# Two transformer layers with experts on one core: pieces of experts and a copy in other places, and idle products ahead of four waits

**Profile.** The page is one execution under the profiler, slowest core; times in us unless marked ns, Lnnn a source line. Parts: engine busy times, 40 slices in busy tenths (PEclk is TensorE's granted clock), DMA queues, the critical chain, the costliest instruction groups (busy, mean ns, idle before and its releaser), DMA issues.

```text
span 957.1 us, 22298 instructions
## 1 busy us (share of the span) xinstructions
PE 857.0 (90%) x9090; PEld 534.5 (56%) x9208; DVE 539.1 (56%) x1373; ACT 462.6 (48%) x842; POOL 171.2 (18%) x327
## 2 busy tenths in 40 slices
PE   3389689899999999899998999999999999999797
PEld 1135366666555656657554556656555566666555
DVE  4382336674686445683777254765668354675344
ACT  1235167653326567653315657754324647755221
POOL 3000264101000245301100045401100026500100
PEclk9799599999999999999999999999999999999799
DMA  7500010000500021000410011000220002000000
GB/s 248 173 2 10 10 47 3 2 3 7 62 1 2 1 51 26 3 2 3 54 14 2 2 38 38 3 2 2 35 34 1 2 16 51 2 3 1 1 1 12
DMA packets 22741, 23.28 MB, mean 24 GB/s; under 512 B 5232, under 2 KB 21488, under 8 KB 22128
## 3 DMA queue, kind: packets, MB, share of 16 engines
q1 hardware_dynamic: 20192, 19.42, 9.2%
q10 hardware_dynamic: 2448, 2.43, 0.9%
HBM read 9.26 MB, written 1.05 MB: 11 GB/s over the span
## 4 chain that ended last, share of the span: by engine, by line
PE 75%; DVE 9%; ACT 5%; POOL 4%; issue 3%; DMA 1%; ACTq 1%; SPq 0%; DVEq 0%; POOLq 0%
PE psum L1655 11%; PE psum L1565 9%; PE psum L1550 7%; PE psum L1668 6%; PE psum L1531 6%; PE psum L1798 5%; PE psum L1865 4%; DVE maxima L1261 4%; PE psum L1534 3%; PE psum L1604 3%; PE psum L1553 3%; PE psum L1806 3%; PE psum L1832 2%; PE psum L1574 2%; PE psum L1595 2%
## 5 line engine op out<-in xcount | busy, mean ns | idle before, releaser
L1261 DVE TENSOR_REDUCE maxima<-psum 128x1 f32<-128x512 f32 (+3 forms) x352 | 213.3, 635 | 66.8 <-PE psum L1534 62.9
L922 ACT ACTIVATE probs<-psum 128x1024 f32<-128x1024 f32 (+3 forms) x256 | 170.7, 704 | 151.7 <-PE psum L1553 149.8
L1655 PE MATMUL psum<-hT,w_w 128*128 128x512 f32 x256 | 123.5, 606 | 1.3 <-DVE wide L1359 1.3
L1531 PE MATMUL psum<-ks,qs 128*128 128x256 bf16 (+3 forms) x457 | 106.0, 298 | 19.9 <-DMA ks<-parts 11.9
L1550 PE MATMUL psum<-qs,ks 128*128 128x256 bf16 (+3 forms) x497 | 105.9, 299 | 15.0 <-DVE maxima L1261 8.5
L1565 PE MATMUL psum<-probs,v_aug 128*12 128x512 f32 (+3 forms) x1024 | 93.1, 436 | 0.0
L1534 PE MATMUL psum<-hidden,ident_b 128*128 128x128 bf16 (+2 forms) x352 | 87.1, 248 | 5.3 <-issue 3.6
L1531 PEld LDWEIGHTS psum<-ks,qs 128*128 128x128 bf16 x512 | 43.7, 99 | 80.1 <-issue 34.5
L763 POOL TENSOR_TENSOR var_eps<-mv,w_eps 128x4 f32<-128x4 f32 x8 | 1.6, 202 | 442.0 <-DVE mv L1202 442.0
L1080 ACT ACTIVATE a_bd<-sT 32x256 f32<-32x256 f32 x192 | 78.8, 410 | 2.3
L1668 PEld LDWEIGHTS psum<-w_w,wide 128*128 128x128 f32 x512 | 64.2, 192 | 23.6 <-issue 19.4
(11 more groups left out here) (153 smaller groups left out, 1271.9 us busy)
## 6 DMA issues: line engine op xcount, KB each, us to landing
w_w<-in_w SPq DMA_DIRECT2D x3, 1024.0 KB, 8.7
qs<-parts SPq DMA_DIRECT2D x48, 64.0 KB
ks<-parts SPq DMA_DIRECT2D x36, 64.0 KB
w_qkv<-in_qkv SPq DMA_DIRECT2D x1, 1536.0 KB, 6.8
qs<-parts SPq DMA_DIRECT2D x48, 32.0 KB
ks<-parts SPq DMA_DIRECT2D x48, 32.0 KB
x_sb<-in_x SPq DMA_DIRECT2D x4, 256.0 KB, 3.5
qs<-m_hi SPq DMA_DIRECT2D x64, 2.0 KB
```

The costliest lines, as they stand in the source:

```text
L922: act.activation(probs[:, n % P_RING, :, 0:width], psum[:, k:k + R, 0:width], ACT.Exp, scale=(1.0 / HD0, 1.0 / HD1 ** 0.5)[a])\
L1261: dve.tensor_reduce(to, s, AX.X, ALU.max)\
L1531: pe.matmul(psum[:, k, n * width:(n + 1) * width], qs[:, C * r + c, t * P:(t + 1) * P], ks[:, c, 0:width], start=(n == 0), stop=True, skip ...
L1655: ins = pe.matmul(psum[:, k + i, :], w[("w1", "w3")[i]][:, e, fc * P:(fc + 1) * P], hT[:, :], start=True, stop=True)
```

**Starting point.**

| | before |
|---|---|
| median of 3 runs | 958.05 us (958.01 to 961.53) |
| profiled execution, its own time | 958.96 us |
| span of the profile | 957.1 us |
| mean granted TensorE clock | 0.971 |
| PE / PEld busy | 857.0 us (90%) / 534.5 us (56%) |
| DVE / ACT / POOL busy | 539.1 (56%) / 462.6 (48%) / 171.2 us (18%) |
| chain that ended last | PE 75%, DVE 9%, ACT 5%, POOL 4%, issue 3% |

**Task.**

```python
# x: (4, 512, 128); four sequences ("batches" b) of N = 512 tokens, D = 128
xn = layernorm(x)
x  = x + L0_attn(xn) + L0_ffn(xn)       # causal attention, 16 heads of 8; gated ffn, hidden 384
xn = layernorm(x)
x  = x + L1_attn(xn) + L1_ffn(xn)

# L1_attn: hierarchical attention, 16 heads of 64, blocks of 16 tokens
qkv = xn @ w_qkv.T
for lvl, (ql, kl, vl) in enumerate(levels):      # lvl 0: exact; above: means of q, k and sums of v
    S = ql @ kl.T;  A = exp(S - S.max(-1));  Ysum += A @ vl;  Asum += A.sum(-1)
out = (Ysum / (Asum + EPS)) @ w_out.T + b_out

# L1_ffn: rmsnorm, causal attention over a 64-wide projection, then 8 experts, top 2 of them
c = rmsnorm(x, g1) @ w_down;  x = x + softmax_attention(c @ wq, c @ wk, c @ wv) @ w_up
t = rmsnorm(x, g2)
gate = top_2(softmax(t @ router_w))
hid = silu(t @ w1[e]) * (t @ w3[e]);  y = sum_e gate[e] * (hid @ w2[e])
return x + y
```

**Modification.** Sixteen pieces of the experts 3 to 5, which stood beside the maxima steps 1 to 19 of the head, stand beside the steps 2 to 21. In the rest, ScalarE takes the first piece of unit 1 (values of token tiles 4 and 5) between `sums(0)` and `weights(0)` instead of ahead of `sums(1)`. `keep_running(n)` issues n bf16 products of an identity with a tile of zeros into PSUM bank 2, which nothing reads: 42 ahead of the first sequence's maxima, 18 ahead of the transposes of its second norm, 11 ahead of those of its rms norm, and 15 ahead of the transposes of the last sequence's junction.

```diff
+IDLE_BANK = 2
+IDLE_STACK, IDLE_NORM, IDLE_ROOT = 42, 18, 11
@@ beside_places
     pieces = both(4) + both(5)
     for k, piece in enumerate(pieces):
-        places.setdefault(("max", 1 + k * (AHEAD[0] - 2) // len(pieces)), []).append(piece)
+        places.setdefault(("max", 2 + k * (AHEAD[0] - 1) // len(pieces)), []).append(piece)
@@ ScalarE, rest
                     pieces = pieces_at(u)
-                    for key in pieces[:1]:
-                        take(key)
+                    if u != 1:
+                        for key in pieces[:1]:
+                            take(key)
                     sums(u)
+                    if u == 0:
+                        take(pieces_at(1)[0])
                     for key in pieces[1:2]:
                         take(key)
                     weights(u, 0)
@@ TensorE
+            def keep_running(n):
+
+                for _ in range(n):
+                    pe.matmul(psum[:, IDLE_BANK, :], ident_b[:, :], zeros[:, :], start=True, stop=True)
@@ TensorE, junction
+                if not after:
+                    keep_running(IDLE_NORM - 3)
                 if b:
                     turn4(b, "tT", ao, h_done, T)
@@ TensorE, head
                 beside(moe, "ffn", expert)
+                if not moe:
+                    keep_running(IDLE_STACK)
                 for n in range(AHEAD[0]):
                     maxima_step(b, 0, n)
                     beside(moe, ("max", n), expert)
@@ TensorE, head
                 pe.wait_ge(in_rest[0], 16 * len(REST))
+                if not moe:
+                    keep_running(IDLE_NORM)
                 turn4(b, "xn1T", xn1, xn1_done, 0)
                 beside(moe, "xn1T", expert)
+                if not moe:
+                    keep_running(IDLE_ROOT)
                 turn4(b, "hT", ao, h_done, 0)
```

**Effect.** New time over old: 0.9896, so faster.

| | before | after |
|---|---|---|
| median | 959.69 us (4 runs, 958.01 to 961.53) | 946.87 us (4 runs, 945.59 to 954.15) |
| ratio | | 0.9896, 95% interval 0.9856 to 0.9936 |
| profiled execution, its own time / span | 958.96 / 957.1 us | 945.89 / 943.7 us |
| mean granted TensorE clock of it | 0.971 | 0.994 |
| PE busy | 857.0 us (90%) | 867.6 us (92%), idle products included |

The change made the kernel faster. The ratio stands for 10 us, with 6 to 14 in the interval; the two traces differ by 13.4 us. One of the four executions after the change took 954.15 us, at a mean granted clock of 0.984; the other three took 945.59 to 947.84 us at 0.991 to 0.994. The same kernel, run again beside the last experiments, took 946.05 us at a ratio of 0.9853 (0.9827 to 0.9878), 14 us.

The account below looks back on a forecast made before the run. The prediction took TensorE to bound the kernel, through its waits and slow clock. Its terms, 5 + 2.5 + 6 + 0.8 + 1.5 = 15.8 us, led from 958.05 to 942 us, range 935 to 949.

Parts of the forecast that it names:

- The second norm: First sequence, 18 and 11 idle products: a faster clock over transposes, c, rotations, values and projections should give 6 us.
- The values' copy: Each of four sequences: taken ahead of unit 0's weights, the copy comes 1.7 us sooner; 1.3 us each, 5 in sum.
- The experts' pieces: First transposed scores' 2.0 us wait for VectorE's maxima: 1 us in each of three sequences, less later maxima; 2.5 in sum.
- The maxima behind the stack: First sequence, behind 42 idle products: the clock gives 0.8 us, as these maxima are half VectorE's.
- The last junction: Last sequence's junction, 15 idle products: clock already dropped, so they may start slow and end late; 1.5 us gained.
- The other side: Clock falls anyway; idle products take 0.43 us each, outlast waits by 6, 3.7, 2 and 3 us: 965 us; slower 0.03.

**Why the prediction was right in its direction and too large in its sum.**

The forecast was 942 us, 15.8 us less, in a range of 935 to 949. The measured medians are 946.87 and, in a second series, 946.05 us. The change gave 10 us (ratio 0.9896, 0.9856 to 0.9936) in the first comparison, where one of four executions took 954.15 us at a lower mean clock, and 14 (0.9853, 0.9827 to 0.9878) in the second, where none did.

**The main cause** is double: idle products that kept TensorE's clock at full speed behind waits of the first sequence, and the shortening of two waits that returned in the sequences (for the values' copy and for the maxima), in about equal parts. With the idle products alone the kernel took 0.9948 of its former time (0.9924 to 0.9973, 5.0 us), with the earlier copy and the moved pieces together 0.9938 (0.9911 to 0.9965, 5.9 us). Neither alone explains the whole, as neither interval reaches that of the second comparison; multiplied they give 0.989, which lies in the interval of the first comparison.

**The second norm, forecast at 6 us: right by the trace.** From the first sequence's output projection to the projection ahead of the wait for the values' copy the changed kernel gained 5.91 us, with the granted clock at 1.00 from 98 to 121 us where it was 0.50 to 0.65. With 9 and 5 products instead of 18 and 11, so that 2.0 and 1.7 us of the waits stayed idle, the clock fell all the same and the kernel took 3.9 us more. In single executions the term is less sure: with only the products of the second norm the kernel took 3.3 us less, with 0.3 to 6.2 in the interval, and four of ten executions stood at the mean clock and the time of the kernel before. The forecast took for granted that a filled wait holds the clock in every execution. Those four speak against it, but there is no trace of them, so whether it was this stretch that they lost is not shown.

**The values' copy, forecast at 1.3 us in each of four sequences, 5 in sum: the step that failed.** It is 0.64 us in a sequence without a fall of the clock, 2.6 in sum, and with the copy alone the kernel took 0.9984 of its time (0.9962 to 1.0007): 1.5 us less, at most 3.6, so 5 is outside the interval. The prediction argued that later exponentials are not pushed, which was true, and left out that they are not pulled forward either. GpSimd takes the subtraction of unit 1 only behind 2.58 us of pair sums of the keys, in program order, so ScalarE's next exponential starts 11.28 us behind the first projection before the change and 11.30 after it. In place of the wait of 1.85 us TensorE waits 0.62 us for those pair sums and about 0.4 us for the next copy of queries. The timelines of the second sequence show it (start, duration, idle time before). Before, with the first projection at 341.89 us:

```profile
349.99 2.58 POOL L827 TENSOR_TENSOR kT<-kT 128x512 f32<-128x512 f32 x4
...
352.91 1.12 PE L1798 MATMUL psum<-xn1T,w_qkv 128*128 128x512 f32 x2 [1.85 <-ACT v_h L1053]
...
353.17 0.42 ACT L1069 ACTIVATE a<-s 128x256 f32<-128x256 f32 x1 [0.31 <-POOL s L848]
```

After, with the first projection at 331.01 us:

```profile
339.12 2.58 POOL L831 TENSOR_TENSOR kT<-kT 128x512 f32<-128x512 f32 x4
...
339.53 0.60 ACT L1057 ACTIVATE v_h<-psum 128x512 f32<-128x512 f32 x1
...
341.66 0.62 POOL L852 TENSOR_TENSOR s<-s,hmx 128x256 f32<-128x256 f32 x1
...
341.92 0.76 PE L1852 MATMUL psum<-kT,qT 64*32 64x32 f32 x64 [0.62 <-POOL kT L831]
...
342.31 0.42 ACT L1073 ACTIVATE a<-s 128x256 f32<-128x256 f32 x1 [0.61 <-POOL s L852]
```

The copy now ends at 340.13 us, and nothing on ScalarE that depends on GpSimd can begin before 342.28.

**The experts' pieces, forecast at 2.5 us in sum: right by the trace.** It shows 0.70 us in each of three sequences, 2.1. The pieces alone gave 1.9 us, though no change lies in the interval too (ratio 0.998, 0.9951 to 1.0009). The last addition of an expert on VectorE, 1.1 us, now stands behind the last maxima, and the wait of 1.96 us is gone.

**The maxima behind the stack, forecast at 0.8 us:** 0.52. From the first score to the output projection of the first sequence the kernel took 52.84 us before and 52.32 after; VectorE, busy with maxima for 4.00 of 4.00 us from 46 to 50 us in both traces, was the limit there at either clock. In a second trace of the changed kernel TensorE ran mostly at half speed behind the stack (PEclk 0.60 from 44 to 48 us), and the stretch took 52.33.

**The last junction, forecast at 1.5 us:** 0.82 between the two traces. The clock fell ahead of the products there, as the forecast had feared: 14 recorded products took 3.95 us instead of 3.2, began 0.33 us late and outlasted the wait. The transposes started 5.92 us behind the up projection instead of 4.75, 1.17 us lost, and the full clock behind them earned 2.0 back. The rows before:

```profile
897.57 1.20 PE L1709 MATMUL psum<-w_up,aoT 64*128 64x128 f32 x8 [0.78 <-ACT aoT L932]
902.32 1.09 PE L1520 MATMUL psum<-w_ident,ao 128*128 128x128 f32 x4 [3.55 <-DVE ao L1228]
```

And after:

```profile
884.96 1.81 PE L1721 MATMUL psum<-w_up,aoT 64*128 64x128 f32 x8 [0.78 <-ACT aoT L936]
887.10 3.95 PE L1525 MATMUL psum<-zeros,ident_b 128*128 128x512 bf16 x14 [0.33 <-issue]
890.88 0.60 PE L1532 MATMUL psum<-w_ident,ao 128*128 128x128 f32 x4
```

But this stretch scatters, and one pair of traces does not fix it. From the last up projection to the end the kernel before took 59.53 us, and four other kernels without products at the junction 59.78 to 60.85. In the traces with them it is 58.74, 60.43 and 58.77 us where the clock fell ahead of the products, and 57.74 in the two where it didn't, 1.8 less than before the change. The means of the two groups differ by 1.5 us, the forecast's size.

**What the prediction didn't see** is that the kernel before lost the clock in the middle of its sequences as well: behind its waits of 2.0 and 1.9 us it fell to half for about 4 us, three times in the trace, 1.4 us for the one that two equal stretches let measure. The page of the profile, in slices of 24 us, rounds these falls away, and only windows of 4 us show them. In the first sequence one of them fell in the stretch behind the copy, which is why that stretch gained 2.29 us and not 0.64.

**The other side,** products that outlast their waits at half speed and 965 us, did not come. It came in small at the last junction alone.

**What to carry to other kernels.**

A wait of some microseconds ahead of a TensorE stretch costs twice, and products that nobody reads can buy the second part back. Here they did where they filled a wait of 4.0 us whole and one of 2.6 us but for 0.39; with 2.0 and 1.7 us left idle they returned almost nothing, and where the clock had fallen ahead of them they ran slow and outlasted their wait. Before a copy is moved ahead for the engine that waits for it, look at what feeds the same unit next: here GpSimd's program order held the rest of the unit in place, and a wait of 1.85 us was worth 0.64. Where single executions of one kernel differ by several microseconds, put the mean granted clock beside each time, and look for its falls in windows of 4 us, not on the page.

**What the runs showed of the hardware.**

- The clock also falls behind waits of about 2 us in a kernel whose TensorE is 90% busy, and not each time: of equal waits of 1.96 us in the kernel before, that at 281.86 us was followed by PEclk 0.57 for 4 us and that 222 us later by 1.00. The Trainium skill, "TensorE: Matmul & The Clock Gate", in "HAM oscillation — how this bites in real kernels", describes such repeated falls behind waits for DMA in a thin matmul; here waits for VectorE and ScalarE did it.
- Of the waits of about 2 us, taking one away left the falls behind the other, in one trace each: with the copy alone PEclk was 0.66 and 0.65 behind the maxima, with the pieces alone 0.59 and 0.57 behind the copy.
- The mean granted clock of single executions of one kernel went from 0.986 to 0.996 with the products alone, and their times from 949.13 us (0.996) to 956.36 us (0.986).
- Behind the products of the stack the clock fell in one execution and not in another with the same idle rest: 2.63 us idle, then PEclk 0.60 from 44 to 48 us; 2.70 us idle, then 1.00. The fall cost no time (52.33 and 52.32 us to the output projection), as VectorE was the limit there.
- The stack's DMAs let TensorE start at 43.43 us in one execution of the changed kernel and at 42.26 in another, whose whole span is the same 943.7 us. The second was still 1.7 us ahead at its last up projection (883.27 against 884.96) and lost it from there to the end (60.43 us against 58.74), with PEclk at 0.50 from 884 to 888 us.
